# Second image loaded, transposed and normed during the first image's spline

### Which function is being tuned?

```python
def _gn(v, G=16, eps=1e-5):            # mean and variance per image and channel group
    g = v.reshape(B_, H_, W_, G, C_ // G)
    m = jnp.mean(g, axis=(1, 2, 4), keepdims=True)
    s = jnp.var(g, axis=(1, 2, 4), keepdims=True)
    return ((g - m) / jnp.sqrt(s + eps)).reshape(v.shape)

def _L0_conv_ref(x, grid, W):          # cubic B-spline of every element, weights per channel
    bases = _spline_bases(x, grid, SPLINE_ORDER)
    return jnp.einsum('...ck,ck->...c', bases, W)

x = x + _L0_conv_ref(_gn(x), L0_conv_grid, L0_conv_W)     # x: (16, 256, 256, 32) f32
x = x + _L1_conv_ref(_gn(x), ...)
x = x + _L2_conv_ref(_gn(x), ...)
x = x + _L3_conv_ref(_gn(x), ...)
```

### What does the change do?

Loading takes only the first image's 32 tiles, straight into their place in `images`. The loads of the knots go first in the queue, and the knot places (`nplace`, `bounds`) are made on GpSimd. The first pair's lanes are fetched at the end of the loading stage. The norm of the first image stands alone. The second image's tiles are landed, transposed, copied (even tiles on ScalarE, odd ones on VectorE) and measured inside the spline's chunks 1 to 25, two tiles a chunk in chunks 1 to 7 and one in chunks 8 to 25. Its norm runs from chunk 28 on, with the spline's steps between its links. The spline uses three PSUM bank pairs in place of four; banks 6 and 7 hold the transposed tiles.

```diff
-        TILES = 2 * NCH
+        TILES = NCH
+        LANDING = 16
+        AHEAD = 8
-            ch.link(V.memset(nplace, 0.0))
-                    last = V.tensor_copy(bounds[rows, d:d + 1], lo[rows, :])
-                    last = V.tensor_copy(bounds[rows, 3 + d:4 + d], hi[rows, :])
+        def turn_tile(eng, n, bank):
+            eng.wait_ge(S(f"landed_{n % LANDING}"), (n // LANDING + 1) * 16)
+            for i in range(NT):
+                last = eng.transpose(PS[:, bank, :].rearrange("p (f n) -> p n f", n=NT)[:, i, :],
+                                     x_tile(n)[:, i * P:(i + 1) * P], ident[:, :])
+            return last
...
 load_images, gpsimd:
+                    spline_places(eng)
+                    eng.wait_ge(copied, TILES - 1)
+                    spline_fetch(eng, range(1), 1)
 load_images, sync:
+                    for dst, src in knot_loads:
+                        eng.dma_start(dst, src).then_inc(S("knots_loaded"), 16)
                     eng.dma_start(ident[:, :], c_ident).then_inc(S("ident_loaded"), 16)
                     for n in range(TILES):
+                        land(eng, n)
+                    eng.wait_ge(copied, TILES - 1)
+                    spline_fetch(eng, range(1), 0)
...
 spline_layer:
+            TWICE = 7
+            LAST_TURN = TILES - TWICE + 1
+            NORM_AT = NSC // 2 - 4
+            def tiles_at(i):
+                if i < 1 or i >= LAST_TURN:
+                    return ()
+                return (2 * i - 2, 2 * i - 1) if i <= TWICE else (i + TWICE - 1,)
 sync:
+                    for k in range(2, NSC // 2):
+                        spline_fetch(eng, range(k, k + 1), 0)
+                        for _ in range(3 if k < 6 else 2):
+                            n = next(rest, None)
+                            if n is not None:
+                                land(eng, n)
 vector:
                             if i < NSC:
                                 clamp(i, 2)
+                            for m in tiles_at(i - 1):
+                                if m % 2:
+                                    copy_tile(m)
+                            for m in tiles_at(i - 2):
+                                measure(m)
+                    advance(NORM_AT * 5)
+                    eng.wait_ge(S("later_measured"), 1)
+                    counts = iter((5, 1, 1, 1, 5, 5, 1, 1, 0, 0, 0, 0))
+                    first_norm_vector(eng, 1, sums, lambda: advance(next(counts)))
 scalar:
+                        for m in tiles_at(i):
+                            if m % 2 == 0:
+                                eng.wait_ge(turned, m + 1)
+                                eng.activation(x_tile(TILES + m), PS[:, 6, :], ACT.Copy).then_inc(by[0], 1)
 tensor:
-                        if i >= 4:
-                            eng.wait_ge(x_summed, i - 3)
+                        if i >= 3:
+                            eng.wait_ge(x_summed, i - 2)
+                            if d == 1:
+                                for m in tiles_at(i):
+                                    if m >= 2:
+                                        eng.wait_ge(by[m % 2], m // 2)
+                                    turn_tile(eng, TILES + m, 6 + m % 2).then_inc(turned, 1)
```

More of the change, by code:

```diff
@@ L252, in spline_constants @@
                     else:
-                        last = V.memset(nplace[rows, d:d + 1], 1.0)
                         last = V.tensor_copy(lead[rows, d:d + 1], half_slope[rows, :])
@@ L256, in spline_constants, with spline_places @@
             ch.link(last)
-        LS = 8
-        EARLY = 2 * LS
-        TILES = 2 * NCH
-        SLOT = [ARENA[:, u * CH:(u + 1) * CH] for u in range(LS)]
-        EARLY_SLOT = [ARENA[:, 8192 + u * CH:8192 + (u + 1) * CH] for u in range(EARLY)]
+        TILES = NCH
+        LANDING = 16
+        AHEAD = 8
+        def spline_places(eng):
+            first, end = knot[:, 0:1], knot[:, 11:12]
+            eng.memset(nplace, 0.0).then_inc(S("places_cleared"), 1)
+            eng.wait_ge(S("knots_loaded"), 16 * len(knot_loads))
+            eng.wait_ge(S("places_cleared"), 1)
+            for d, slots in enumerate(SLOTS):
+                for k, (kind, m) in enumerate(slots):
+                    rows = slice(C * k, C * k + C)
+                    t = slice(m, m + 1)
+                    lo, hi = {"right": (knot[:, t], end), "left": (first, knot[:, t]),
+                              "square": (first, end), "shifted": (first, end)}[kind]
+                    eng.tensor_copy(bounds[rows, d:d + 1], lo[rows, :])
+                    last = eng.tensor_copy(bounds[rows, 3 + d:4 + d], hi[rows, :])
+                    if kind in ("right", "left"):
+                        last = eng.tensor_scalar(nplace[rows, d:d + 1], knot[rows, t], -1.0, None, ALU.mult)
+                    elif kind == "shifted":
+                        last = eng.memset(nplace[rows, d:d + 1], 1.0)
+            last.then_inc(S("places_made"), 1)
         SC = 512
@@ L269, in build_program, with x_tile, land @@
         SQ = [ARENA[:, 8192 + k * 4 * SC:8192 + (k + 1) * 4 * SC] for k in range(4)]
+        def x_tile(n):
+            return X[:, n * CH:(n + 1) * CH]
+        def land(eng, n):
+            if n >= LANDING + TILES:
+                eng.wait_ge(S("later_turned"), n - LANDING - TILES + 1)
+            elif n >= LANDING:
+                eng.wait_ge(S("turned"), n - LANDING + 1)
+            eng.dma_start(x_tile(n).rearrange("p (n f) -> p n f", f=P), x_v[n])\
+               .then_inc(S(f"landed_{n % LANDING}"), 16)
+        def turn_tile(eng, n, bank):
[4 more added lines that the diff above has]
+            return last
         def load_images():
-            loaded, turned, copied = [S(f"loaded_{u}") for u in range(LS)], S("turned"), S("tile_in_place")
-            def x_tile(n):
-                return X[:, n * CH:(n + 1) * CH]
+            turned, copied = S("turned"), S("tile_in_place")
+            BANKS = 8
             with nc.Block() as block:
@@ L311, in _ @@
                     for n in range(TILES):
[L312 to L324, removed]
+                        if n >= BANKS:
+                            eng.wait_ge(copied, n - BANKS + 1)
+                        turn_tile(eng, n, n % BANKS).then_inc(turned, 1)
                 @block.scalar
@@ L329, in _, with every_second @@
                         eng.wait_ge(turned, n + 1)
-                        eng.activation(x_tile(n), PS[:, n % LS, :], ACT.Copy).then_inc(copied, 1)
+                        eng.activation(x_tile(n), PS[:, n % BANKS, :], ACT.Copy).then_inc(copied, 1)
                 @block.vector
                 def _(eng):
-                    tiles = iter(range(TILES))
+                    tiles, links = iter(range(TILES)), iter(range(1000))
+                    def every_second():
+                        if next(links) % 2:
+                            measure()
                     def measure():
@@ L399, in norm_vector @@
             ch.link(eng.scalar_tensor_tensor(nshift, gmean, -1.0, nscale, ALU.mult, ALU.mult))
[L400 to L422, removed]
+            if layer == 2:
                 ch.link(eng.tensor_scalar(row_shift[:, :], nshift, bias[2][:, :], None, ALU.add))
@@ L438, in norm_vector, with first_norm_vector @@
             assert ch.n == NORM_LINKS[layer]
+        def first_norm_vector(eng, e, sums, meanwhile=None):
+            pe_done, act_done = S(f"first_norm_pe_{e}"), S(f"first_norm_act_{e}")
+            ch = Chain(eng, S(f"first_norm_chain_{e}"), meanwhile)
+            one, n = slice(e, e + 1), NCH * 6
+            mean, var = mv[:, 2 * e:2 * e + 1], mv[:, 2 * e + 1:2 * e + 2]
+            ch.link(eng.bn_aggr(mv[:, 2 * e:2 * e + 2], stats[:, e * n:(e + 1) * n]))
+            eng.wait_ge(pe_done, 1)
+            ch.link(eng.tensor_copy(gmean[:, one], sums[0]))
+            ch.link(eng.tensor_tensor(dmean[:, one], mean, gmean[:, one], ALU.subtract))
+            ch.link(eng.tensor_tensor(dsq[:, one], dmean[:, one], dmean[:, one], ALU.mult))
+            ch.link(eng.tensor_tensor(pvar[:, one], dsq[:, one], var, ALU.add))
+            eng.wait_ge(pe_done, 2)
+            ch.link(eng.tensor_scalar(geps[:, one], sums[1], EPS, None, ALU.add))
+            eng.wait_ge(act_done, 1)
+            ch.link(eng.reciprocal(nscale[:, one], gstd[:, one]))
+            ch.link(eng.scalar_tensor_tensor(nshift[:, one], gmean[:, one], -1.0, nscale[:, one], ALU.mult, ALU.mult))
+            ch.link(eng.tensor_tensor(inv[:, one], nscale[:, one], nscale[:, one], ALU.mult))
+            at, std, mean = e * 9, gstd[:, one], gmean[:, one]
+            eng.tensor_scalar(ktab[:, at:at + 6], bounds, std, mean, ALU.mult, ALU.add)
+            eng.tensor_scalar(ktab[:, at + 6:at + 9], nplace, std, mean, ALU.mult, ALU.subtract)
+            part = [ws6[:, e * 6 + k * 3:e * 6 + k * 3 + 3] for k in range(2)]
+            eng.tensor_scalar(part[0], lead[:, 0:3], nscale[:, one], None, ALU.mult)
```

(115 more changed lines are left out.)

23 lines of the change are left out of this document (7 added, 16 removed).

### What did one profiled run look like?

The page is one execution under the profiler, slowest core; times in us unless marked ns, Lnnn a source line. Parts: engine busy times, 40 slices in busy tenths (PEclk is TensorE's granted clock), DMA queues, the critical chain, the costliest instruction groups (busy, mean ns, idle before and its releaser), DMA issues. The chain is left out here.

```text
span 1166.0 us, 24217 instructions; the slowest of 8 cores (1162.2 to 1166.0 us)
## 1 busy us (share of the span) xinstructions
PE 1041.4 (89%) x9854; PEld 519.3 (45%) x9854; DVE 885.8 (76%) x1578; ACT 828.0 (71%) x942; POOL 580.1 (50%) x640
## 2 busy tenths in 40 slices
PE   5739999999999999954699999999999998489998
PEld 4422222222222225744455545555555554456665
DVE  4878999999999998954788945555555556797787
ACT  4649999999999996631799634554455442379898
POOL 4036666757566640000788524444444444299574
PEclk8979999999999999975577899999999999679999
DMA  8977878778787862024000020000000000013334
GB/s 237 284 193 184 196 182 192 179 184 196 177 195 177 195 145 73 1 53 169 8 1 1 1 86 1 1 1 1 1 1 1 1 1 1 3 52 122 112 125 172
DMA packets 51870, 113.94 MB, mean 98 GB/s; under 512 B 13952, under 2 KB 14464, under 8 KB 51504
## 3 DMA queue, kind: packets, MB, share of 16 engines
q1 hardware_dynamic: 38640, 78.24, 24.2%
q0 software_dynamic: 13120, 34.16, 12.4%
HBM read 28.47 MB, written 16.78 MB: 39 GB/s over the span
## 5 line engine op out<-in xcount | busy, mean ns | idle before, releaser
L583 PE MATMUL ps<-arena,w_taps 128*32 128x512 f32 x3072 | 359.9, 600 | 14.3 <-ACT arena L569 10.6
L569 ACT ACTIVATE arena<-arena,spline_knots 128x2048 f32<-128x2048 f32 x192 | 363.6, 1987 | 8.1 <-DVE arena L535 8.1
L499 POOL DMA_DIRECT2D arena<-images x256 | 229.6, 905 | 183.8 <-DVE arena L535 113.6
L535 DVE TENSOR_SCALAR arena<-arena,spline_knots 128x2048 f32<-128x2048 f32 x192 | 257.0, 1342 | 34.2 <-PE ps L583 21.0
L1397 POOL TENSOR_TENSOR images<-images,arena 64x256 f32<-64x256 f32 (+1 forms) x192 | 133.6, 696 | 191.8 <-ACT arena L1370 181.8
L583 PEld LDWEIGHTS ps<-arena,w_taps 128*32 128x32 f32 x3072 | 85.9, 109 | 287.5 <-issue 169.7
L1338 DVE SCALAR_TENSOR_TENSOR arena<-ps,small,arena 128x128 f32<-128x128 f32 (+1 forms) x256 | 90.1, 352 | 127.9 <-PE ps L1458 127.3
L1458 PE MATMUL ps<-arena,w_taps 128*128 128x130 f32 (+1 forms) x1024 | 182.4, 301 | 2.2
L1458 PEld LDWEIGHTS ps<-arena,w_taps 128*128 128x128 f32 x1024 | 133.4, 190 | 99.3 <-DVE arena L1338 99.3
L1028 POOL COPY arena<-images 64x512 f32<-64x512 f32 x128 | 157.5, 1254 | 38.4 <-PE ps L1128 37.7
L1370 ACT ACTIVATE arena<-ps,small 128x520 f32<-128x520 f32 x64 | 44.5, 695 | 153.2 <-DVE arena L1338 149.6
(11 more groups left out here) (182 smaller groups left out, 1104.8 us busy)
## 6 DMA issues: line engine op xcount, KB each, us to landing
arena<-images SPq DMA_DIRECT2D x256, 128.0 KB, 4.5
arena<-images POOLq DMA_DIRECT2D x256, 128.0 KB, 4.7
arena<-in_x SPq DMA_DIRECT2D x64, 256.0 KB, 6.1
out<-arena SPq DMA_DIRECT2D x64, 256.0 KB, 2.0
arena<-in_r_pack SPq DMA_DIRECT2D x8, 1024.0 KB, 7.3
arena<-in_k_pack SPq DMA_DIRECT2D x2, 1024.0 KB, 8.3
w_taps<-in_w SPq DMA_DIRECT2D x40, 4.0 KB, 1.6
w_forward<-in_c_dw POOLq DMA_DIRECT2D x1, 128.0 KB, 4.2
```

The lines of the kernel that those rows point to most:

```text
L499: eng.dma_start(PAIR[k % 2][lane * C:(lane + 1) * C, q * 2 * SC:(q + 1) * 2 * SC], X[q * C:(q + 1) * C, k * 2 * SC:(k + 1) * 2 * SC])\
L535: eng.tensor_scalar(SQ[n % 4].rearrange("p (q n) -> p q n", q=Q), u, ktab[:, at + d:at + d + 1], ktab[:, at + 3 + d:at + 4 + d], ALU.max, ...
L569: eng.activation(SQ[n % 4], SQ[n % 4], ACT.Square, bias=ktab[:, at + 6 + d:at + 7 + d]).then_inc(squared, 1)
L583: last = eng.matmul(PS[q * C:(q + 1) * C, i % 4 * 2 + part, :], diag[:, at:at + C], SQ[n % 4][:, q * SC:(q + 1) * SC], start=(d == 0), sto ...
```

### What were the times without the change?

| | us |
|---|---|
| time, median of 3 runs | 1169.81 (1166.21 to 1170.44) |
| the profiled execution, its own time | 1167.84 |
| span of the profiled core (the slowest, core 2) | 1166.0 |
| spans of the eight cores | 1162.2 to 1166.0 |
| TensorE busy (matmul) over the span | 1041.4 (89%) |
| VectorE busy | 885.8 (76%) |
| ScalarE busy | 828.0 (71%) |

### What was expected?

The prediction took DMA to bound the load and ScalarE the spline, with VectorE close behind at 92%. Gaining 32 us at the start and giving back 23 made -9 us: 1161 us, 8 times in 10 between 1149 and 1174.

### Did it help?

Change in run time: -0.21%.

| | before | after |
|---|---|---|
| time, median of 17 runs each | 1168.97 us | 1165.22 us |
| ratio | | 0.9979, 95% interval 0.9970 to 0.9988 |
| profiled execution, its own time | 1167.84 us | 1162.31 us |
| span of its slowest core | 1166.0 us (core 2) | 1160.5 us (core 7) |
| first clamp starts, median of 8 cores | 81.8 us | 62.4 us |

The change makes the kernel about 2.5 us faster by the ratio (0.21%; the interval is 1.4 to 3.5 us); the medians differ by 3.75 us. The two clamp rows show how: the spline starts 19.4 us earlier and lasts 16.2 us longer. What lies behind the last clamp is nearly alike in both kernels (median of the eight cores 722.1 us before and 720.7 us after).

A forecast was written before the change was run, and what follows sets the result against it.

The forecast's parts named there:

- The first clamp at about 50 us: Start of the spline: its first clamp was expected at about 50 us in place of 81.96, so 32 us gained.
- The 3 us of the kernel before: Ahead of the first clamp: 3.1 us behind a spread DMA, which lanes fetched early were to take away.
- The load ends 29 us earlier: Loading stage: with 32 tiles of 256 KB at 0.91 us each, the load was to end some 29 us earlier.
- Fits under 38 us of load: Loading stage: VectorE's other work, about 12 us beside 20 us of statistics, was to fit under 38 us of load.
- The norm of one image: First norm: one image in place of two was to save one aggregate (1.0 us) and half of the bounds.
- The spline pays 23 us: Spline: 18 us for tiles in the chunks, some 3 for the second norm, perhaps 2 for waits; 23 us given back.
- +1.4 and +0.45: Spline chunks: us added on VectorE, +1.4 in each of 7 two-tile chunks, +0.45 in 18 one-tile chunks, 18 us in all.
- waits of coupled engines: Spline: engines waiting for each other were to cost perhaps 2 us, beside some 3 us of second norm on VectorE.
- The DMA queues hold both lanes and tiles in the spline: Spline chunks: spread DMAs take 4.5 us a chunk, a tile adds 0.9, which still fits into 6.15.
- Later layers untouched: Behind the spline: the later layers were to stay untouched by the change; no gain or loss was counted there.
- The strongest way to the other side: Load and spline: shared queues, lane waits and engine bursts cost 1 us in each of 25 chunks, 3 in load; 1189 us.

### Why the prediction missed

The prediction was 1161 us within 1149 to 1174, a gain of 9 us as 32 won less 23 lost. The time was 1165.22 us, inside the range, but the gain is 2.5 us by the ratio (3.75 us between the medians), less than half of the forecast. That the miss is this small is luck: the start of the spline fell short by 12.6 us and the spline's extra length by 6.8, and the two errors partly cancel.

Main cause: the spline starts only 19.4 us earlier in place of 32. The first image is measured at 44.8 us and its norm done at 57.7, but VectorE waits 6.91 and 5.69 us at the ends of two stages (one `nc.Block` each, which all five engines must finish before any goes on), and both waits are for the DMAs that make the spline's copies of the data, the lanes. At the first end SyncE was still issuing them until 49.2 us, and GpSimd, which had issued its own by 44.5, waited for its queue to drain until 51.4 us and came last. At the second SyncE came last, at 63.1 us, with lanes and four tiles. With load, norm and spline put into one stage, the kernel took 1158.41 us, and the last clamp came 6.8 us earlier.

Point by point:

- **The first clamp at about 50 us: the step that failed.** It came at 62.4 us (60.7 to 63.4 over the cores). The prediction counted the lanes fetched early as a wait of 3 us taken away, and put what they hold up at nothing. The fetch cost SyncE 9.2 us for each eight lane DMAs of 128 KB, and GpSimd 3.9 us to issue eight and a wait of 6.3 to 7.8 us behind them for its queue to drain. The change moved the first pair's fetch to the end of the load's stage and the second pair's, with four tiles, into the norm's. So in place of 3 us taken away there are 12.6 us of waits, on the profiled core. With only the load's and the norm's stages joined, one wait of 10.09 us stood in place of the two, and the time was 1164.12 us: the wait hangs on the lanes ahead of a stage's end more than on the number of ends.
- On this point the Trainium skill ("DMA: Bandwidth & Descriptors", section "Issuing engines are not separate DMA queues") says that starting DMAs from several engines saves only the sequencer's time to start them, usually small beside the DMA itself. The trace differs in the size: 9.21 us of SyncE for the first eight lane DMAs, about 1.15 us each (the median over the whole kernel is 0.7), where one lands in a median 4.5 us.
- **The 3 us of the kernel before** were read as a wait for a lane DMA to land. The norm ended at 78.83 us there and the first clamp began at 81.96, but all engines left the norm's stage only at 80.94 us, when GpSimd's drain (74.00 to 80.76 us) was over. So 2.1 of the 3.1 us were already a stage's end held by lanes, beside a norm of 8.3 us that VectorE needed in any case.
- **The load ends 29 us earlier: mis-sized.** The last statistic ends at 44.8 us against 70.2, 25.4 us earlier. The tiles themselves are in place 28 us earlier (the last copy ends at 40.6 against 68.8 us), nearly as forecast. But VectorE ends 4.2 us behind the last tile in place of 1.4: nine statistics queue behind the spline's constants from 39.36 to 44.80 us. "Fits under 38 us of load" summed the work, and left out that it can't all be done before the last tiles.
- **The norm of one image:** from aggregate to last operation 57.71 - 51.70 = 6.0 us against about 8.3 before, 2 us saved as forecast.
- **The spline pays 23 us: right in mechanism, too large.** It lasts 16.2 us longer. Two-tile chunks take 6.87 us and one-tile chunks 5.98, against 5.68 for a chunk before, so +1.19 and +0.30 where +1.4 and +0.45 were forecast. Of the 16.2 us, 15.5 fall to the 24 chunks in which tiles are taken in and 1.6 to the six behind them with the last statistics and the second norm (for the norm and for waits of coupled engines 3 and 2 us were forecast); the rest of the spline is a little shorter. That VectorE sets this pace is shown: with 31 of the second image's 32 statistics left out the last clamp came 5.7 us earlier and the time fell to 1158.97 us. The forecast took VectorE's old work as 5.2 us a chunk; back to back its five operations need 5.07, which leaves more room.
- **The DMA queues hold both lanes and tiles in the spline:** right; on no core did a clamp wait for lanes between 80 and 260 us. Behind that, in the second image's half, the cores have 6 to 10 such waits each, 7.9 to 12.9 us together and the longest 3.0 to 5.4 us, more than before (1.3 to 7.5 us together), but this half took no longer (179.1 against 179.9 us). **Later layers untouched:** right, 720.7 against 722.1 us behind the last clamp.
- **The strongest way to the other side**, tiles and lanes in one queue and clamps that wait, did not occur in the change itself. It did when the second pair's lanes were issued at the start of the spline's stage: the first clamp came 5 us earlier, and waits for lanes of 2.1 and 4.3 us gave it back (1164.09 us).

What stays open: the 5 us that the kernel with all in one stage still waits for its first lanes. There GpSimd issues both pairs' lanes in one row, and the DMA engines are full (share 1.00) from 40 to 55 us; the first pair fetched alone was not tried. Fetching lanes (both pairs) after 16 tiles delayed the last statistics by 8 us, as the DMA queues had no room. How much of either wait would be left with SyncE's issues alone, or GpSimd's drain alone, taken away was not measured either; by the times at which the two came to the stage ends it would be nearly all, as they came within 1.9 us of each other.

### What carries over to other kernels?

Count DMA issues as work of the engine that makes them, and on GpSimd the transfers too, and look at a stage's end for the engine that comes last: a prefetch put at the end of a stage held every engine there. When a phase is halved, ask again what ends last in it; here the small work beside the load had come to outlast it. Work hidden under a stage where one engine is at 92% and another at 100% is paid for in large part: 16 us here for 25 us of load taken away.

### What did the hardware show?

The end of a stage waits for GpSimd's DMAs: in the change all engines left the load's stage at 51.6 us, right behind GpSimd's DRAIN (43.63 to 51.42 us). With eight lane DMAs issued ahead of it, GpSimd's DRAIN took 6.3 to 7.8 us in the change, and 0.05 us in a stage in which it had issued none (the norm's, with the second pair's lanes issued in the spline's stage).

The same eight 128 KB copies within SBUF took 3.9 us to issue on GpSimd (7.2 us in the kernel before, at 81.44 us), and on SyncE 10.5 us and, 14 us later in the same kernel, 4.9 us (load, norm and spline in one stage, from 38.84 and from 52.71 us). What slows the issue was not isolated; in the change SyncE's first eight fell together with a DMA share of 0.98.

When the spline starts, TensorE is at its lower clock. In the profile after, its granted clock (the number behind the five busy times), by stretch:

```profile
70.00:72.00 2.00, 2.00 (x16) 0.43 (x12) 1.35 (x1) 2.00 (x2) 0.00 (x0) 0.50 0.08 28
72.00:74.00 2.00, 2.00 (x24) 0.59 (x20) 0.67 (x1) 2.00 (x2) 0.00 (x0) 0.88 0.00 0
```

It had been nearly idle from 40 us on, and ran its first matmuls of the spline, from 66.8 us, at 0.50 (1.2 of 2.4 GHz) until about 72 us. The kernel before did much the same after its norm (0.50 from 84 to 88 us), and the first two chunks took 11.0 us there and 10.7 after, so this is no visible part of the difference.
